# DLRM tower: first hot table in two halves, layer 3 on column tiles, one more chunk by one-hot

### What does this kernel compute?

```python
# ids: 2048 x 40; tbl_f: 1000 to 125000 rows x 32; W: 780 x 32 x 32
e = stack([tbl_f[ids[:, f]] for f in range(40)], axis=1)     # 2048 x 40 x 32
vi, vj = e[:, I, :], e[:, J, :]                              # all 780 pairs i < j
z = einsum('bke,kef,bkf->bk', vi, W, vj)                     # 2048 x 780
h = concatenate([z, dense_ctx], axis=1)                      # 2048 x 796
h = maximum(h @ W_top1 + b_top1, 0)                          # 512
h = maximum(h @ W_top2 + b_top2, 0)                          # 256
y = h @ W_top3                                               # 2048 x 1
```

### What does the change do?

The first hot table is loaded in halves by ScalarE's and SyncE's queues, ahead of the index load, of which only the first chunk's columns come first. Layer 3 computes four 128-column quarters in four column groups, drained as 128x128 and stored from every 32nd partition. HOT[2] goes from 2 to 3: in group 2 the third chunk comes by one-hot, not by gather, and group 1's side steps take the denser placement that the kernel already has for a next group with three hot chunks (layer 1's last tile in 3 pairs of quads, layer 2 in two of one, the one-hot chunk in the last six).

```diff
-HOT = [3, 3, 2, 2]
+HOT = [3, 3, 3, 2]
+CHUNK_IDS = FPC * ROW_TILES
-        y_sb = sb("y_sb", [1, B])
+        y_sb = sb("y_sb", [P, P])
...
+            def second_half_of_first_table():
+                cols = slice(table_at(0, FPC // 2) * E, table_at(1, 0) * E)
+                sp.dma_start(z_flat[:HOT_P, stage_at + cols.start:stage_at + cols.stop], hot_tables[:, cols]).then_inc(
+                    s_tab[0], 16)
...
-                sp.dma_start(out[g:g + 1, :], y_sb[:]).then_inc(s_out, 16)
-
-            sp.dma_start(ids_sb[:], ids).then_inc(s_ids, 16)
+                sp.dma_start(out[ROW_TILES * g:ROW_TILES * g + ROW_TILES, :], y_sb[0:P:E, :]).then_inc(s_out, 16)
+
+            sp.dma_start(ids_sb[:, 0:CHUNK_IDS], ids[:, 0:CHUNK_IDS]).then_inc(s_ids, 16)
+            second_half_of_first_table()
+            sp.dma_start(ids_sb[:, CHUNK_IDS:], ids[:, CHUNK_IDS:]).then_inc(s_ids_rest, 16)
             table(1)
...
+                if k == 1:
+                    pool.wait_ge(s_ids_rest, 16)
...
-                    act.copy(y_sb[:], shared_ps[0:1, :]).then_inc(s_drained, 1)
+                    act.copy(y_sb[:], shared_ps[:, 0:P]).then_inc(s_drained, 1)
...
-                act.wait_ge(s_tab[c], 16)
+                act.wait_ge(s_tab[c], 16 * (2 if c == 0 else 1))
...
-            act.dma_start(words(stage_at, 0), hot_tables[:, 0:table_at(1, 0) * E]).then_inc(s_tab[0], 16)
+            first_half = slice(0, table_at(0, FPC // 2) * E)
+            act.dma_start(z_flat[:HOT_P, stage_at:stage_at + first_half.stop], hot_tables[:, first_half]).then_inc(
+                s_tab[0], 16)
...
                 for k in range(N_M2):
-                    mm = pe.matmul(shared_ps[0:1, :], w3_sb[:, k:k + 1], h2_sb[:, k, :],
-                                   start=(k == 0), stop=(k == N_M2 - 1))
+                    for j in range(ROW_TILES):
+                        mm = pe.matmul(shared_ps[E * j:E * j + 1, 0:P], w3_sb[:, k:k + 1],
+                                       h2_sb[:, k, P * j:P * j + P], start=(k == 0), stop=(k == N_M2 - 1))
                 mm.then_inc(s_filled, 1)
```

More of the change, by code:

```diff
@@ L381, in dlrm_kernel @@
         s_ids = sem("s_ids")
+        s_ids_rest = sem("s_ids_rest")
         s_hot_ids = sem("s_hot_ids")
@@ L638, in last_parts @@
             def last_parts(c):
-                dve.wait_ge(s_tab[c], 16)
+                dve.wait_ge(s_tab[c], 16 * (2 if c == 0 else 1))
                 dve.tensor_tensor(words(left_at, c), words(stage_at, c), upper_halves(stage_at, c),
@@ L925 @@
     ids_half = nc.dram_tensor("ids_half", (len(HOT_LIST), FPC * B), FP16).ap()
-    y = nc.dram_tensor("y", (GROUPS, B), F32, kind="ExternalOutput").ap()
+    y = nc.dram_tensor("y", (GROUPS * ROW_TILES, P), F32, kind="ExternalOutput").ap()
     tables = {f: ap[f"tbl_{f}"] for f in ORDER[FPC * min(HOT):]}
```

### Where does the old version spend its time?

How to read it: one execution, slowest core, us unless ns; L and a number is a source line. 1 busy time by engine, 2 the same in 40 slices (tenths; PEclk the granted TensorE clock), 3 DMA queues, 4 the chain that set the end, 5 groups by cost and what they waited for, 6 DMA issues and landing times.

```text
span 686.5 us, 11754 instructions
## 1 busy us (share of the span) xinstructions
PE 643.9 (94%) x5114; PEld 198.0 (29%) x5114; DVE 535.8 (78%) x516; ACT 72.1 (11%) x111; POOL 469.3 (68%) x488
## 2 busy tenths in 40 slices
PE   6888986988999999999999998999999999999998
PEld 4322322312233333222133332223223322223323
DVE  2969986999977989787877987778786667777761
ACT  4300100100001100110011100101111101011003
POOL 6777777777777777777777777777777777770000
PEclk9999998999999999999999999999999999999999
DMA  5562210110210211201110110010111001010000
GB/s 147 137 222 80 44 13 12 44 15 13 44 16 14 39 20 19 39 13 14 14 17 13 14 13 13 14 14 14 14 15 16 15 13 14 13 15 1 1 1 0
DMA packets 18769, 20.47 MB, mean 30 GB/s; under 512 B 8403, under 2 KB 16499, under 8 KB 18462
## 3 DMA queue, kind: packets, MB, share of 16 engines
q0 software_dynamic: 15360, 7.90, 9.1%
q1 hardware_dynamic: 3212, 11.30, 4.9%
q10 hardware_dynamic: 146, 0.53, 0.2%
HBM read 19.64 MB, written 0.05 MB: 29 GB/s over the span
## 4 chain that ended last, share of the span: by engine, by line
POOL 64%; issue 20%; PE 15%; DMA 1%; ACT 0%; DVE 0%
POOL rows L512 64%; PE u_ps L783 4%; PE z_ps L795 4%; PE shared_ps L702 3%; PE shared_ps L755 1%; PE u_ps L837 1%; PE u_ps L702 1%; PE shared_ps L707 1%; DMA ids_sb<-ids 0%; DMA rows<-tbl,ids_sb 0%; PE u_ps L777 0%; PE shared_ps L734 0%; DVE prod L668 0%; ACT h_sb L601 0%; ACT y_sb L605 0%
## 5 line engine op out<-in xcount | busy, mean ns | idle before, releaser
L512 POOL DMA_INDIRECT rows<-tbl,ids_sb x480 | 468.5, 976 | 148.1 <-issue 145.9
L668 DVE TENSOR_TENSOR prod<-u_ps,e_t 128x1024 f32<-128x1024 f32 x400 | 470.5, 1217 | 120.8 <-PE u_ps L783 86.1
L783 PE MATMUL u_ps<-e_t,w_sb 32*128 32x512 f32 x1440 | 207.0, 644 | 19.2 <-DVE prod L668 17.7
L795 PE MATMUL z_ps<-prod,ones 128*32 128x512 f32 x1600 | 198.8, 602 | 0.0
L702 PE MATMUL shared_ps<-z_t,w_sb 128*128 128x512 f32 x210 | 101.2, 613 | 0.0
L783 PEld LDWEIGHTS u_ps<-e_t,w_sb 32*128 32x128 f32 x1440 | 56.9, 183 | 144.8 <-DVE prod L668 97.9
L795 PEld LDWEIGHTS z_ps<-prod,ones 128*32 128x32 f32 x1600 | 39.5, 109 | 143.6 <-DVE prod L668 76.8
L724 PE MATMUL shared_ps<-onehot,tab 125*32 125x512 bf16 x972 | 64.0, 397 | 7.8 <-DVE onehot L634 7.1
L634 DVE TENSOR_SCALAR onehot<-idh,row_no 125x2048 bf16<-125x2048 f16 (+2 forms) x100 | 63.4, 664 | 0.0
L702 PEld LDWEIGHTS shared_ps<-z_t,w_sb 128*128 128x128 f32 x210 | 36.5, 189 | 61.9 <-issue 47.5
L724 PEld LDWEIGHTS shared_ps<-onehot,tab 125*32 125x32 bf16 x972 | 25.2, 99 | 52.9 <-issue 24.1
(11 more groups left out here) (39 smaller groups left out, 79.6 us busy)
## 6 DMA issues: line engine op xcount, KB each, us to landing
rows<-tbl,ids_sb POOLq DMA_INDIRECT x480
idh<-ids_half SPq DMA_DIRECT2D x8, 500.0 KB
w_sb<-w SPq DMA_DIRECT2D x1, 1792.0 KB
w_sb<-w_int SPq DMA_DIRECT2D x1, 1152.0 KB, 9.7
w_sb<-w_int SPq DMA_DIRECT2D x1, 896.0 KB
w_sb<-w_int SPq DMA_DIRECT2D x1, 640.0 KB, 8.2
z_t<-hot_tables SPq DMA_DIRECT2D x1, 531.2 KB
w_sb<-w SPq DMA_DIRECT2D x1, 512.0 KB
```

The costliest lines, as they stand in the source:

```text
L512: pool.indirect_dma_start(out=rows[:, slot, t * FPC + f, :], out_offset=None, in_=tables[ORDER[FPC * c + f]], in_offset=bass.IndirectOffse ...
L668: dve.tensor_tensor(prod[:, n % PROD_SLOTS, 2 * half:2 * half + 2, :], u_ps[:, bank:bank + 2, :], e_i, ALU.mult).then_inc(s_prod, 1)
L783: mm = pe.matmul(u_ps[:, half_banks(n, r), :], w_sb[E * r:E * r + E, q * P:(q + 1) * P], e_t[E * r:E * r + E, e_slot(g, QUADS[q][0]), :], ...
L795: mm = pe.matmul(z_ps[E * unit:E * unit + E, :], ones[:, E - FPC - FPC * pos:2 * E - FPC - FPC * pos], prod[:, n % PROD_SLOTS, unit, :], s ...
```

### How long did it take before?

| | |
|---|---|
| median time | 688.71 us |
| profiled execution | 688.28 us, span 686.5 us |
| TensorE busy | 643.9 us (94%) |
| VectorE busy | 535.8 us (78%) |
| GpSimd busy | 469.3 us (68%) |
| ScalarE busy | 72.1 us (11%) |
| granted TensorE clock, mean | 0.99 |

### What was expected?

TensorE, 94% busy, was taken as paced by GpSimd's gathers at a few places; 688.7 - 5.9 - 0.7 - 3.6 - 0.3 + 6.7 + 2.0 - 0.7 = 686.2, less 1.0 gives 685.2 us, range 681.0 to 689.5.

### Faster or slower?

| | before | after |
|---|---|---|
| median | 688.43 us (4 runs) | 679.85 us (679.57 to 680.44, 4 runs) |
| profiled execution | 688.28 us, span 686.5 us | 679.94 us, span 678.1 us |
| mean granted TensorE clock | 0.990 | 0.995 |

A forecast was written before the change was run, and what follows sets the result against it.

The forecast's parts named there:

- Late waits for rows: Groups 2 and 3, after 320 us: TensorE's six waits for gathered rows vanish as gathers come about 20 us earlier, -5.9 us.
- Price of the one-hot chunk: Group 1: 102 matmuls +6.7 us, less 1.0 for starved ones in the mean; product waits +2.0 us; four transposes gone, -0.7 us.
- Layer 3 and the last copy: Layer 3 from 1.9 to 1.0 us in each of four groups, -3.6 us; shorter last copy, about -0.3 us.
- The start: Group 0: halved first table lands some 4 us sooner, but TensorE meets the 4.7 us wait earlier; only -0.7 us kept.
- The way to slower: Group 1: VectorE's 11.4 us of new comparisons stall TensorE for most of their length, about 692 us; chance of slower 0.14.

### Why was the prediction right in its direction and too small in three terms?

The forecast was 685.2 us (681.0 to 689.5), faster. The change took 679.85 us, outside this range, and 681.06 us in a repeat on another chip, just inside it. The direction and the places of the gain were right; three terms of the sum were too small.

The main cause of the gain: a shorter layer 3, some 5.2 us, and an earlier start, some 2.2 us, reach the end because, with one gathered chunk less, TensorE no longer waits for rows from GpSimd's gathers in groups 2 and 3. With the shorter layer 3 and the earlier start kept and only that chunk gathered again, the kernel took 685.88 us, 2.4 us under the kernel before (688.25 us), and TensorE waited 9.0 us for gathered rows after 330 us, where the kernel before waits 5.9 us. With the chunk by one-hot and nothing else changed it took 687.84 us, no difference that can be told. Together they gave 6.8 to 8.6 us.

- **Late waits for rows, forecast -5.9 us: this step failed.** I expected TensorE's six waits for gathered rows after 320 us to vanish and priced them at their own length. With 15 of that chunk's 16 gathers left out and no one-hot work added, they did vanish and the kernel took 680.73 us, 7.5 us less (interval 5.5 to 8.7). Left at nothing was the half clock behind a wait. After the longest one, 1.98 us, eight matmuls took 1.92 us where they had taken 1.14 us, and 36 one-hot matmuls 2.99 us, against 2.13 us at full clock: 1.7 us more.
- **Price of the one-hot chunk, forecast +6.7 - 1.0 + 2.0 - 0.7 = +7.0 us: the sum was right, its parts were not, which is luck.** The kernel with the chunk by one-hot and the one with its gathers merely left out are 687.84 - 680.73 = 7.1 us apart. In group 1 the one-hot chunk made TensorE busy for 6.1 us more, not 5.7 us, and idle for 0.8 us more, not 2.0 us.
- **Layer 3 and the last copy, forecast -3.6 - 0.3 = -3.9 us: mis-sized.** I estimated 1.0 us for layer 3 in each group and it took 0.66 us, against 1.89 us: 4 x 1.23 us, and 0.30 us at the last copy, is 5.2 us. With the wide layer 3 put back the kernel was 1.95 us faster than the kernel before, and the change 6.8 us in its repeat: 4.9 us apart.
- **The start, forecast -0.7 us: mis-sized.** I expected what VectorE gains to be waited away in group 0, except what GpSimd's first gather gains. With the start put back the change took 683.25 us against 681.06 us on the same chip: 2.2 us. VectorE began 3.6 us sooner and TensorE's waits for rows in group 0 grew by 1.5 us (from 6.0 to 7.5 us), so the mechanism held in part. GpSimd's first gather moved by 0.9 us, but its 80th, the last of the chunk that the longest wait is for, ended 1.6 us sooner (108.15 against 109.75 us), because fewer gathers on the way were lengthened beside comparisons of VectorE (last section). This was read from traces, not tried alone, and it is not fixed: with the same start and the wide layer 3 the 80th gather ended at 109.88 us, as late as before (109.83 us).
- **The way to slower, VectorE's comparisons stalling TensorE: did not come.** The 18 comparisons took 8.4 us, not the 11.4 us of their mean, and in the stretch where they stand, 240 to 345 us, waits for products were 1.8 us, against 1.9 us before.

The three short terms are 1.6 + 1.3 + 1.5 = 4.4 us; with them my sum is 685.2 - 4.4 = 680.8 us, between the two measurements. The 1.2 us between these were not traced to a cause.

### What carries over to other kernels?

Where two engines take turns at setting the pace, first find the last wait at which the slower one is met. In this kernel, savings ahead of that wait went largely into it (9.0 us of waits where there had been 5.9 us), and savings behind it, or after the wait was gone, showed in the time. A change that is neutral alone can therefore be what makes others pay, so it is to be tried together with them. And a wait of TensorE is to be priced with what may run behind it at half clock, not by its own length alone.

### What did the runs show of the hardware?

**Half clock came behind some waits of TensorE of about 2 us, and not behind others.** The stretch behind the longest wait of the kernel before, 4.7 us, shows it undiluted (length, busy us of PE, PEld, DVE, ACT, POOL with their instructions, then the granted clock, the DMA share and GB/s):

```profile
105.00:110.00 5.00, 1.55 (x16) 0.16 (x8) 4.02 (x5) 0.00 (x0) 3.92 (x4) 0.87 0.07 10
110.00:115.00 5.00, 3.78 (x16) 1.43 (x20) 0.57 (x1) 0.59 (x1) 3.78 (x4) 0.50 0.10 13
```

TensorE is busy for 1.55 of 5 us, and the next 5 us are granted 0.50, which is 1.2 GHz. In the same trace a wait of 1.98 us, ending at 418.51 us, is followed by a stretch at 0.73, in which eight matmuls take 1.92 us. In the trace of the change with the chunk gathered again, a wait of 2.11 us costs nothing behind it:

```profile
538.80 0.66 PE L749 MATMUL shared_ps<-eye,rows 128*128 128x128 f32 x4 [2.11 <-DMA rows<-tbl,ids_sb]
539.39 1.14 PE L798 MATMUL u_ps<-e_t,w_sb 32*128 32x512 f32 x8
```

The same eight matmuls take 1.14 us there, and the granted clock is 1.00. What decides between the two was not found.

**A gather beside a comparison of VectorE can take 1.37 us and not 0.94 us.** The timelines of GpSimd and of VectorE in the kernel before, at the same time:

```profile
102.62 1.37 POOL L512 DMA_INDIRECT rows<-tbl,ids_sb  x1 [0.30 <-issue]
104.29 0.94 POOL L512 DMA_INDIRECT rows<-tbl,ids_sb  x1 [0.30 <-issue]
105.54 1.37 POOL L512 DMA_INDIRECT rows<-tbl,ids_sb  x1 [0.30 <-issue]
107.22 0.94 POOL L512 DMA_INDIRECT rows<-tbl,ids_sb  x1 [0.30 <-issue]
```

```profile
102.43 0.74 DVE L634 TENSOR_SCALAR onehot<-idh,row_no 125x2048 bf16<-125x2048 f16 x1
103.09 2.34 DVE L668 TENSOR_TENSOR prod<-u_ps,e_t 128x1024 f32<-128x1024 f32 x2
105.36 0.74 DVE L634 TENSOR_SCALAR onehot<-idh,row_no 125x2048 bf16<-125x2048 f16 x1
```

The gather at 104.29 us, beside the products, is not longer. In this trace all 28 gathers above 1.2 us after 40 us overlap a comparison of 125x2048. But 16 of the 38 that begin during some comparison stay below 1.2 us, so the overlap alone does not decide it. Between 66 and 109 us, ahead of the longest wait of group 0, the kernel before has 8 gathers above 1.2 us and the change with the old start 7; the change has 4, its repeat 5, and the change with the wide layer 3 has 6. At 0.43 us each, 2 to 4 fewer are 1 to 2 us of GpSimd's pace, so the time also depends on how the two engines fall against each other. The Trainium skill, page "SBUF — State Buffer", section "Who interferes with whom", says that VectorE in a mode with two ports and GpSimd hold a shared pair of ports for a whole instruction, and the other one waits. The 1.37 us beside comparisons agree, though not every gather beside one is longer and no run here took the comparisons away.

**Narrow column groups work side by side even at one output row each.** The 16 records of the new layer 3, of 128 columns each, took 0.66 us, and the four wide ones, of 512 columns, 1.89 us. Both have 2048 columns in all, so one after the other at the wide rate they would have needed the same 1.89 us.
